# Graph attention in one gathering pass in place of two, with a running maximum

**Profile.** The page is one execution under the profiler, slowest core; times in us unless marked ns, Lnnn a source line. Parts: engine busy times, 40 slices in busy tenths (PEclk is TensorE's granted clock), DMA queues, the critical chain, the costliest instruction groups (busy, mean ns, idle before and its releaser), DMA issues. The chain is left out here.

```text
span 22853.9 us, 1507589 instructions
## 1 busy us (share of the span) xinstructions
PE 17982.8 (79%) x634096; PEld 12418.6 (54%) x634097; DVE 11599.1 (51%) x43075; ACT 7833.0 (34%) x33967; POOL 7710.9 (34%) x12846
## 2 busy tenths in 40 slices
PE   0000555578887777899999999999999999999998
PEld 0000333343334656566666666666666666666665
DVE  6401333347776666555555555555555555555555
ACT  1000000038885111144444444444444444444443
POOL 6776777427777777200000000000000000000000
PEclk9999777789999899999999999999999999999999
DMA  1001333300001333300000000000000000000000
GB/s 39 1 5 43 105 105 105 61 13 2 2 2 46 102 103 102 81 2 2 2 2 2 2 2 2 2 2 2 2 2 2 2 2 2 2 2 2 2 2 13
DMA packets 394297, 554.46 MB, mean 24 GB/s; under 512 B 201454, under 2 KB 278674, under 8 KB 392850
## 3 DMA queue, kind: packets, MB, share of 16 engines
q0 software_dynamic: 263728, 455.21, 7.8%
q1 hardware_dynamic: 130530, 98.80, 1.4%
HBM read 493.23 MB, written 60.22 MB: 24 GB/s over the span
## 5 line engine op out<-in xcount | busy, mean ns | idle before, releaser
L1357 PE MATMUL banks<-ls_wake 128*1 128x512 bf16 x65000 | 5790.6, 379 | 0.0
L1351 POOL TENSOR_TENSOR ls_d<-ls_sf,ls_cell 128x2 f32<-128x2 f32 x6250 | 1238.2, 198 | 11919.2 <-ACT ls_sf L1412 11919.2
L1396 PE MATMUL banks<-ls_w,ls_ht 128*2 128x64 f32 x200000 | 3937.2, 219 | 1.2 <-issue 1.2
L517 PE MATMUL banks<-ag_rows,ag_pick 128*128 128x256 f32 x3328 | 1202.7, 525 | 3057.2 <-DMA ag_rows<-y_table,ag_idx 3026.5
L1448 DVE STREAM_TRANSPOSE ls_f_cols<-banks 128x64 f32<-128x64 f32 x6250 | 1563.5, 250 | 3296.3 <-PE banks L1390 3296.3
L1412 ACT ACTIVATE ls_sf<-ls_f_cols 128x2 f32<-128x2 f32 x6250 | 1278.3, 205 | 5648.1 <-DVE ls_f_cols L1448 5648.1
L1396 PEld LDWEIGHTS banks<-ls_w,ls_ht 128*2 128x2 f32 x200000 | 3099.4, 85 | 1.3 <-issue 1.3
L1390 PE MATMUL banks<-ls_w,ls_ht 128*1 128x64 f32 x100000 | 2525.8, 218 | 390.1 <-issue 0.2
L517 PEld LDWEIGHTS banks<-ag_rows,ag_pick 128*128 128x128 f32 x3328 | 830.0, 261 | 3429.4 <-DMA ag_rows<-y_table,ag_idx 2423.4
L1390 PEld LDWEIGHTS banks<-ls_w,ls_ht 128*1 128x1 f32 x100000 | 1352.9, 82 | 2361.5 <-DVE ls_ht L1460 2361.0
L1401 PE MATMUL banks<-ls_w,ls_ht 128*1 128x64 f32 x100000 | 2541.3, 219 | 0.9 <-issue 0.9
(11 more groups left out here) (307 smaller groups left out, 24933.7 us busy)
## 6 DMA issues: line engine op xcount, KB each, us to landing
ag_rows<-y_table,ag_idx POOLq DMA_INDIRECT x1664
mx_rows<-alpha_dst_table,mx_idx POOLq DMA_INDIRECT x1664
at_rows<-wh_table,at_idx POOLq DMA_INDIRECT x1664
projections<-xp_out SPq DMA_DIRECT2D x49, 512.0 KB, 2.6
rec_table<-st_rec,st_idx POOLq DMA_INDIRECT x1563, 2.1
ls_xp<-projections SPq DMA_DIRECT2D x1250, 12.0 KB
ls_xp<-projections SPq DMA_DIRECT2D x1250, 8.0 KB, 1.5
rec_table<-zero POOLq DMA_DIRECT2D x5, 2496.0 KB, 18.1
```

The source lines that it names most:

```text
L517: m = nc.tensor.matmul(sums[k], pick[:, u, :], rows[:, u, :], start=u == 2 * k, stop=u == 2 * k + 1)
L1357: nc.tensor.matmul(bank_wake[32 * j:32 * j + 1, :], wake[:, 0:1], wake[:, :], start=True, stop=True, tile_position=(0, 32 * j))
L1396: m = nc.tensor.matmul(bank_ig[32 * j:32 * j + 2, 0:HD], ht[:, v, c, 1 - r:3 - r], w[:, c, j, lo:lo + HD], start=False, stop=(r, c) == (1, ...
```

**Starting point.**

- median of three runs: 22,854.96 us
- the profiled execution: 22,855.64 us, span 22,853.9 us
- busy in the span: PE 79%, DVE 51%, ACT 34%, POOL 34%
- granted TensorE clock, mean: 0.96
- maximum: first to last gather: 4999.4 to 7146.8 us
- attention: first to last gather: 7162.8 to 9311.3 us

**Reference program.**

```python
Wh = (h @ W.T + b).reshape(N, HEADS, HEAD_DIM)            # 4 heads of 64
alpha_src = jnp.einsum('nhd,hd->nh', Wh, a_src)
alpha_dst = jnp.einsum('nhd,hd->nh', Wh, a_dst)
e = jax.nn.leaky_relu(alpha_src[idx_i] + alpha_dst[idx_j], 0.2)
m = jax.ops.segment_max(e, idx_i, num_segments=N)
ex = jnp.exp(e - m[idx_i])
denom = jax.ops.segment_sum(ex, idx_i, num_segments=N)
att = ex / denom[idx_i]
out = jax.ops.segment_sum(att[:, :, None] * Wh[idx_j], idx_i, num_segments=N)
```

**Change tried.** The two stages become one loop over the 208 halves. A table row now holds Wh, alpha_dst in f32, and alpha_dst once more as three bf16 parts whose sum is exact (1064 bytes); POOL makes the parts in the heads stage. A small stage of DVE operations marks where a pair's block differs from the one before (FL). In the loop a half is worked on in four periods:

- in its own: one-hots (DVE), penalties (ACT);
- one later: ACT collects the parts, PE turns them (`turn_alpha`), ACT copies them; PE adds to each item's bank the penalty and, for each head, a product of a column selector `spread` (broadcast) with the turned parts (`masked`); DVE reduces (`reduce`); PE turns the bf16 penalties in place of the f32 one-hots (`turns`, in one bank), ACT scales them back (`copy_turned`); ACT fetches alpha_src of each pair's block (`alpha_src`, with four block numbers read into registers);
- two later: DVE scans the maxima over the pairs, with a reset where the block changes, and forms the shift m and the shift before it (`nodes`); ACT takes the exponential of their difference (`fading`); PE fetches the edges' values (`scores`), softmax and exponentials as before; messages of two items on DVE and of six items on ACT, head by head;
- three later: PE sums each pair (`collect`, two banks); DVE multiplies the block's numerators by the fade and adds the sum (`fold`).

A ring of four holds gathered rows; a slot is gathered again when both engines' messages of its last half are done. ACT's period has the order written in its `period` below, DVE's and PE's likewise. The block numbers are now read by DVE and ACT and not by PE. Below, the core of the diff, indented less; the steps that it leaves out (softmax, picks, scores, collect) differ from before only in their counters and tiles.

```diff
-BIG = 3.0e38
+BIG = float(2 ** 100)
+PARTS3 = 3
+RW = D + HEADS + HEADS * PARTS3 // 2
+RING = 4
+HALVES = NI // HU
+BODIES = HALVES // RING
+HP = HU // 2
...
-    wh, prod = sb("wh_out", [P, GB, D]), sb("wh_prod", [P, 6, D])
+    wh, prod = sb("wh_out", [P, GB, RW]), sb("wh_prod", [P, 6, D])
-            sp.wait_ge(evac, b + 1)
-            sp.dma_start(wh_rows(g)[b * P:(b + 1) * P, :], wh[:, u, :]).then_inc(stored[u], 16)
-    sp.wait_ge(scored, NB)
-    sp.dma_start(g["ad"].rearrange("(b p) h -> p b h", p=P), g["AS"][:, 0:NB, HEADS:2 * HEADS]).then_inc(ad_stored, 16)
-    sp.wait_ge(ad_stored, 16)
+            sp.wait_ge(split, 4 * (b + 1))
+            sp.dma_start(g["rows"][b * P:(b + 1) * P, :], wh[:, u, :]).then_inc(stored[u], 16)
...
+    for b in range(NB):
+        alpha = wh[:, b % GB, D:V]
+        part = wh[:, b % GB, V:RW].bitcast(BF16).rearrange("p (k h) -> p k h", k=PARTS3)
+        pool.wait_ge(evac, b + 1)
+        nc.gpsimd.tensor_copy(part[:, 0, :], alpha).then_inc(split, 1)
+        pool.wait_ge(split, 4 * b + 1)
+        nc.gpsimd.tensor_tensor(left[:, :], alpha, part[:, 0, :], ALU.subtract).then_inc(split, 1)
+        pool.wait_ge(split, 4 * b + 2)
+        nc.gpsimd.tensor_copy(part[:, 1, :], left[:, :]).then_inc(split, 1)
+        pool.wait_ge(split, 4 * b + 3)
+        nc.gpsimd.tensor_tensor(part[:, 2, :], left[:, :], part[:, 1, :], ALU.subtract).then_inc(split, 1)
...
-            vec.tensor_tensor(wh[:, u, :], ps[4 + b % 4][:, 0:D], bias[:, 0:D], ALU.add).then_inc(evac, 1)
-            vec.tensor_tensor(g["AS"][:, b, :], ps[4 + b % 4][:, D:W], bias[:, D:W], ALU.add).then_inc(scored, 1)
+            vec.tensor_tensor(wh[:, u, 0:V], ps[4 + b % 4][:, 0:V], bias[:, 0:V], ALU.add).then_inc(evac, 1)
+            vec.tensor_tensor(g["AS"][:, b, 0:HEADS], ps[4 + b % 4][:, V:W], bias[:, V:W], ALU.add).then_inc(scored, 1)
...
+    def gather(i, r):
+        pool.wait_ge(staged, at(i, r, 1, 1))
+        if not isinstance(i, int):
+            pool.wait_ge(messaged, at(i, r, 1, 1 - RING))
+            pool.wait_ge(messaged_act, at(i, r, 1, 1 - RING))
+        own_wait(pool, g)
+        for u in range(HU):
+            pool.indirect_dma_start(rows[:, r, u, :], None, g["rows"],
+                                    bass.IndirectOffsetOnAxis(ap=idx[:, r, u:u + 1], axis=0)).then_inc(g["got"][r], 16)
...
+    def messages(i, r):
+        landed(act, i, r)
+        act.wait_ge(exped, at(i, r, 1, 1))
+        for u in range(MV, HU):
+            for k in range(HEADS):
+                m = nc.scalar.activation(msg[r % 2][:, u, k, 0:HD], rows[:, r % RING, u, k * HD:(k + 1) * HD], ACT.Copy,
+                                         scale=msg[r % 2][:, u, k, HD:HD + 1])
+        m.then_inc(messaged_act, 1)
+    def copy_turned(i, r):
+        for q in range(2):
+            act.wait_ge(turned, at(i, r, 2, q + 1))
+            nc.scalar.activation(pick_t[:, 4 * q:4 * q + 4, :].rearrange("p u e -> p (u e)"), tp[:, :], ACT.Copy,
+                                 scale=1.0 / BIG, bias=1.0).then_inc(tcopied, 1)
+
+    def period(i, r):
+        if there(i, r - 1):
+            gather_alpha(i, r - 1)
+            copy_alpha(i, r - 1)
+        if there(i, r - 2):
+            carry(i, r - 2)
+            fading(i, r - 2)
+        if there(i, r - 1):
+            alpha_src(i, r - 1)
+        if there(i, r - 2):
+            exponentials(i, r - 2)
+            messages(i, r - 2)
+        if there(i, r + 2):
+            stage_index(i, r + 2)
+        if there(i, r):
+            penalties(i, r)
+        if there(i, r - 1):
+            copy_turned(i, r - 1)
...
+    def masked(i, r, k):
+        pe.wait_ge(penned, at(i, r, 2, k // 2 + 1))
+        pe.wait_ge(adt, at(i, r, 1, 1))
+        pe.wait_ge(reduced, at(i, r, HP, k - 1) + FREE_BANKS)
+        for u in (2 * k, 2 * k + 1):
+            bank = ps[2 * (k % 2) + u % 2]
+            nc.tensor.matmul(bank[:, :], pen[:, r % 2, u, :], ident4.rearrange("p h e -> p (h e)"), start=True, stop=False)
+            for h in range(HEADS):
+                c = u * HEADS + h
+                m = nc.tensor.matmul(bank[:, h * P:(h + 1) * P], spread[:, c:c + 1].to_broadcast([K3, P]), alpha_t[:, r % 2, :],
+                                     start=False, stop=h == HEADS - 1)
+        m.then_inc(maxed, 1)
+
+    def turns(i, r):
+        for q in range(2):
+            if q > 0 or there(i, r - 1):
+                pe.wait_ge(tcopied, at(i, r, 2, q))
+            pe.wait_ge(penned, at(i, r, 2, q + 1))
+            for n in range(4):
+                m = nc.tensor.matmul(tp[:, n * P:(n + 1) * P], pen[:, r % 2, 4 * q + n, :], ident4[:, 0, :], start=True, stop=True)
+            m.then_inc(turned, 1)
...
+    def period(i, r):
+        if there(i, r - 1):
+            turn_alpha(i, r - 1)
+        for k in range(HP):
+            if there(i, r - 3):
+                collect(i, r - 3, k)
+            if there(i, r - 1):
+                masked(i, r - 1, k)
+            if k == 0 and there(i, r - 2):
+                scores(i, r - 2)
+        if there(i, r - 1):
+            turns(i, r - 1)
...
+    def nodes(i, r):
+        now, alpha, shift = most[:, r % 2, :, :], node[:, r % 2, 0, :, :], node[:, r % 2, 1:3, :, :]
+        dve.wait_ge(reduced, at(i, r, HP, HP) + FREE_BANKS)
+        dve.wait_ge(carried, at(i, r, 1, 1))
+        dve.wait_ge(placed_as, at(i, r, 1, 1))
+        flat = lambda t: t[:, r % 2, :, :].rearrange("p h k -> p (h k)")
+        vec.tensor_tensor_scan(flat(most), flat(reset), flat(best), -BIG, ALU.add, ALU.max).then_inc(stepped, 1)
+        dve.wait_ge(stepped, at(i, r, NODE, 1))
+        vec.tensor_tensor(sums_m[:, 0, :, :], alpha, now[:, :, 1:HP + 1], ALU.add).then_inc(stepped, 1)
+        vec.tensor_tensor(sums_m[:, 1, :, :], alpha, now[:, :, 0:HP], ALU.add).then_inc(stepped, 1)
+        dve.wait_ge(stepped, at(i, r, NODE, 3))
+        vec.scalar_tensor_tensor(out=shift, in0=sums_m[:, :, :, :], scalar=0.2, in1=sums_m[:, :, :, :], op0=ALU.mult, op1=ALU.max).then_inc(stepped, 1)
+        dve.wait_ge(stepped, at(i, r, NODE, 4))
+        vec.tensor_tensor(drop[:, r % 2, :, :], node[:, r % 2, 2, :, :], node[:, r % 2, 1, :, :], ALU.subtract).then_inc(stepped, 1)
+        dve.wait_ge(stepped, at(i, r, NODE, 5))
+        vec.tensor_scalar(drop[:, r % 2, :, :], drop[:, r % 2, :, :], 0.0, None, ALU.min).then_inc(stepped, 1)
...
+    def fold(i, r, k, blocks):
+        acc = g["NUM"][:, ds(blocks[k], 1), :].rearrange("p a n -> p (a n)")
+        heads = g["NUM"][:, ds(blocks[k], 1), :].rearrange("p a (h d) -> p (a h) d", h=HEADS)
+        if k == 0:
+            dve.wait_ge(faded, at(i, r, 1, 1))
+        dve.wait_ge(added, at(i, r, HP, k) + FREE_BANKS)
+        vec.tensor_tensor(heads, heads, fade[:, r % 2, :, k:k + 1].to_broadcast([P, HEADS, HD + 1]), ALU.mult).then_inc(scaled, 1)
+        dve.wait_ge(scaled, at(i, r, HP, k + 1))
+        dve.wait_ge(summed, at(i, r, HP, k + 1))
+        vec.tensor_tensor(acc, acc, sums[k % 2][:, 0:W], ALU.add).then_inc(added, 1)
+
+    def period(i, r):
+        old, mid, new = there(i, r - 3), there(i, r - 2), there(i, r - 1)
+        if mid:
+            nodes(i, r - 2)
+        if old:
+            blocks = blocks_of(mybir.EngineType.DVE, i, r - 3)
+            fold(i, r - 3, 0, blocks)
+        if there(i, r):
+            picks(i, r, 0)
+        if mid:
+            softmax(i, r - 2)
+        if new:
+            reduce(i, r - 1, 0)
+        if old:
+            fold(i, r - 3, 1, blocks)
+        if new:
+            reduce(i, r - 1, 1)
+        if mid:
+            messages(i, r - 2)
+        if old:
+            fold(i, r - 3, 2, blocks)
+        if new:
+            reduce(i, r - 1, 2)
+        if there(i, r):
+            picks(i, r, 1)
+        if old:
+            fold(i, r - 3, 3, blocks)
+        if new:
+            reduce(i, r - 1, 3)
```

More of the change, by code:

```diff
@@ L892, in stage_maxima @@
 def stage_maxima(nc, sb, sem, g):
[L893 to L903, removed]
+    pool_ = g["ADE"][:, :, :].rearrange("p n h -> p (n h)")
@@ L914, in _ @@
+            for r in range(RING):
+                gather(0, r)
+            with pool.Fori(1, BODIES) as i:
+                for r in range(RING):
+                    gather(i, r)
         @block.scalar
         def _(act):
[L916 to L933, removed]
-                                         ACT.Copy, scale=BIG, bias=-BIG).then_inc(penned, 1)
@@ L936, in _ @@
+            act.wait_ge(consts, 1)
+            for r in range(2):
+                stage_index(0, r)
+            for r in range(RING):
+                period(0, r)
+            with act.Fori(1, BODIES - 1) as i:
+                for r in range(RING):
+                    period(i, r)
+            for r in range(RING):
+                period(BODIES - 1, r)
+            for r in range(3):
+                period(BODIES, r)
         @block.tensor
         def _(pe):
-            pe.wait_ge(consts, 3)
@@ L939, in _, with turn_alpha @@
```

(41 more changed lines are left out.)

311 lines of the change are left out of this document (147 added, 164 removed).

**Forecast.** POOL's indirect gathers were taken to bound both old stages, 10.4 us a half. New loop: 208 x 14.6 = 3037, +37 = 3074 in place of 4352.9, 1279 us less: 21,577 us, range 21,200 to 22,000.

**Effect.** New time over old: 0.9667, so faster.

The changed kernel takes 22,099.78 us (median of 4 runs, 22,097.76 to 22,101.29) against 22,856.75 us before (4 runs): ratio 0.9667, 95% interval 0.9651 to 0.9684. I had forecast 21,577 us and a range up to 22,000. The sign is right, 757 of the 1279 us are there, and the rest is missing.

A forecast was written before the change was run, and what follows sets the result against it.

The forecast's parts named there:

- The chain that sets the period: Queue order of DVE, ACT and PE sets the loop's period: 14.3 us, with PE's clock 14.6; chance 0.49.
- PE's clock: Half clock on 4.1 us of PE work in the loop, between none (0) and +0.9: +0.3 us a period.
- Rival E: All costs without a row lie at their upper ends: 17 us a period, time 22,076 us; chance 0.12.
- DVE in one period: Sum of DVE's work in a period of the new loop: 13.5 us, folds 3.92 and maxima 4.66 of it.
- Rival B: DVE alone is the bound, the softmax never waits: 13.5 us a period, time 21,348 us; chance 0.15.
- ACT in one period: Sum of ACT's work in a period, waits left out: 10.4 us, with 24 scaled copies at 0.24 each.
- rival C: ACT sets the pace, scaled copies staying 0.293 us apart: 15.6 us a period, time 21,785 us; chance 0.16.
- PE in one period: Sum of PE's work in a period at full clock: 10.0 us, a masked pair's products 0.9 to 1.3.
- Around the new loop: Heads' split of alpha, new mask stage, loop's start and drain, with barriers: 37 us above 208 full periods.
- D: Rival: POOL stays the bound, 10.45 us a period, time 20,713 us; chance 0.02.
- F: Rival: slower than before, POOL's gather descriptor work held while DVE works: up to 23.5 us a half, 23,428 us; chance 0.03.
- G: Rival: POOL held by DVE's work within SBUF alone: 15.3 us a period, time 21,722 us; chance 0.03.

The follow-up runs named there:

- e1: Changed kernel plus PE products that nobody reads, 36 between the two turns and 12 after the second: 21,484.14 us, ratio 0.9404.
- e3: e1's unread products and e2's move of the scores, both in the changed kernel: 21,314.35 us, ratio 0.9329.
- e4: Changed kernel with ACT making the second penalty of a half in the next period, after alpha's copy: 21,823.26 us, ratio 0.9553.
- e5: Changed kernel with all three edits (unread products, scores ahead of the first masked pair, second penalty later): 21,218.4 us, ratio 0.9283.
- e7: e3 without DVE's multiply of the numerators by the fade, which is left out: 21,315.79 us, ratio 0.9326.
- e11: e5 without DVE's multiply of the numerators by the fade, which is left out: 21,217.25 us, ratio 0.9284.
- e6: e5 with DVE making the messages of one item in place of two, ACT of seven: 21,393.08 us, ratio 0.936.
- e13: e5 with 18 and 6 unread PE products in place of 36 and 12: 21,401.13 us, ratio 0.9366.
- e9: e5 with DVE making the messages of three items instead of two, ACT of five: 21,303.25 us, ratio 0.9318.
- e10: e5 with DVE making the messages of four items instead of two, ACT of four: 21,394.29 us, ratio 0.9357.
- e12: e5 with three items' messages on DVE and the fade's multiply left out: 21,209.11 us, ratio 0.928.
- e14: e12 (fade left out) with 18 and 6 unread PE products in place of 36 and 12: 21,103.18 us, ratio 0.9236.
- e2: Changed kernel with PE's scores ahead of the first masked pair, one wait for alpha's turned copy added: 22,095.81 us, ratio 0.9671.
- e8: Changed kernel with only the 12 unread PE products after the second turn: 21,751.39 us, ratio 0.9517.

**Why the prediction was wrong.**

**The step that failed** is the last one of "The chain that sets the period": PE's clock, +0.3 us a half. It measures 17.02 - 14.09 = 2.93 us (the changed kernel less e1). Over 208 halves the misjudged period makes 208 x (17.02 - 14.6) = 503 us; the stretches around the loop add 12 and what lies outside the stage 9: the 524 us by which the profiled execution missed. I put a price on the mean clock of the attention, and even that reading was wrong: by the earlier trace rows PE was busy for 0.86 and 0.76 of the two stages, and 10 of 14 us is 0.71, not between them but below both. Nor did I ask where the half clock would lie. Of PE's idle time, 2.9 us a half, 2.0 is one block, the wait for the turned bank; behind it stand, in order, alpha's turn, the first collect, the first masked pair and the scores, all on the chain. In the half shown they cost +1.0 (collect), +0.8 (masked pair, 1.71 in place of 0.88) and +1.7 (scores); on the mean it is less, since halves with more full clock in them take 15.8 us and those with less 18.2.

**Rival E was right in its number by luck.** Its 17 us and 22,076 us lie 24 us from the result, but of its terms the loads stand idle for 0.5 us and not 0.6, the products of 128 columns take the lower end at full clock, and dependent steps start 0.22 apart and not 0.3. Its half clock, +0.9 by the share of time and not by place, is a third of what was measured.

**The rest of the chain held.** Without its clock term it was 14.3 us; e1 has 14.09. Its order is what e3 and e4 move. The softmax's wait at full clock is 1.24 us, forecast 0.7, since DVE is there sooner.

**DVE in one period**: 13.5 us was too much: it is busy 1370.08/117.5 = 11.7 us, and in e5 a whole half, gaps included, takes 12.79. A fold takes 0.80, not 0.98 (multiply to add 0.45 apart, I had 0.63), that is 0.7 of it. The scan (0.20) and the messages (0.68) are as said. Ahead of the first fold, where the block numbers are loaded and the fade is awaited, DVE stands idle for 0.5 us on the mean, in the open, as said. Rival B, DVE alone the bound, is refuted for every version where it was tried: e7 and e11 without the multiply are no faster.
```profile
6511.08 0.42 DVE L1223 TENSOR_TENSOR numerators<-numerators,at_fade 128x260 f32 x1
6511.53 0.42 DVE L1226 TENSOR_TENSOR numerators<-numerators,banks 128x260 f32 x1
```
**ACT in one period**: right. The 24 copies take 5.84 us, 0.24 apart as taken, so rival C's reason is gone; but its place, ACT's own row of work, is the floor at full clock once the order and the clock are mended, 12.6 to 12.7 us (e6, e13). The 239 ns that I estimated from the Trainium skill ("ScalarE: Activation LUTs", What ACT_TABLE_LOAD costs) agree with this row.
```profile
6510.41 5.84 ACT L1048 ACTIVATE at_msg<-at_rows,at_msg 128x64 f32<-128x64 f32 x24
```
**PE in one period**: right at full clock, 12.79 - 0.2 - 2.8 = 9.8 us in e5, forecast 10.0. A masked pair takes 0.88 (0.9 to 1.3), for a product of 128 columns costs the lower end: (0.88 - 2 x 0.22)/8 = 0.055.

**Around the new loop**: 3589.1 - 208 x 17.02 = 48.9 us, forecast 37. POOL's split ends 2.5 us after the last evacuation and the mask stage starts 5.0 after it (5.4 said); that stage takes 3.2 us (4 said); the first rows are there 25.6 us after the loop's start (23 said), with the gather of 13.29 us beside the memset. The rest I put down to a start and a drain at the longer period; no run takes them apart.

**POOL**: not the bound, its wait is 6.9 us a half (D, F and G fall). The mean gather is 0.990 us, and 0.986 in e5, where DVE is busy 91% of the time.

**What to carry to other kernels.**

Ask of a new loop not only how busy TensorE is on the mean, but where its idle block lies and what stands behind it in its queue: if that is what the next engine waits for, price those instructions at half clock, here 2.9 of 17 us. When an edit comes out slower than expected, look at the granted clock of single halves first: in e9 and e10 that was most of the loss, and the mean of 0.97 hardly showed it. A test with unread products in the idle block shows the size in one run; but they are a load of their own too, and half of them gained 106 us where they were the bound (e12 to e14) and lost 183 us where the clock was (e5 to e13). The same edit is worth nothing that can be told from no change (e2, ratio 0.9671 against 0.9667) or 170 us (e1 to e3), as the clock allows.

**What I had not expected of the hardware.**

With the same instructions in every half the granted clock alternates: with 12 unread products (e8) the halves go 16.0, 14.7, 16.0, 14.7 us through most of the stage. In e14 about every fourth half (53 of 207) falls to 1.2 GHz for a part and takes up to 15.2 us in place of 11.6, though PE never waits over 0.6 us; in e9 it falls with no wait over 0.3 us. What makes it fall there is not shown. That idle time between PE's bursts makes the clock swing between its levels is said in the Trainium skill ("TensorE: Matmul & The Clock Gate", HAM oscillation), and the traces agree: 0.73 in the changed kernel, 1.00 in e1. The alternation from half to half, and its size, stood in no row of before.
